# Routed places of a mixture of experts: a table written by scattering transfers, or a sum of one-hot products in a PSUM bank

**Profiler page.** How to read it: one execution, slowest core, us unless ns; L and a number is a source line. 1 busy time by engine, 2 the same in 40 slices (tenths; PEclk the granted TensorE clock), 3 DMA queues, 4 the chain that set the end, 5 groups by cost and what they waited for, 6 DMA issues and landing times. The chain is left out here.

```text
span 1614.2 us, 24615 instructions
## 1 busy us (share of the span) xinstructions
PE 1440.2 (89%) x7002; PEld 1007.9 (62%) x7003; DVE 1024.8 (63%) x2075; ACT 981.4 (61%) x2423; POOL 579.0 (36%) x828
## 2 busy tenths in 40 slices
PE   4689989899898998988789899899999999999986
PEld 4464756557566565654457778666666666666774
DVE  4566767687676877766635642367676766774366
ACT  3578767687676877768633111267676767775333
POOL 2112332323223232231312077245555555553024
PEclk9688999979899797998899999899999999999998
DMA  5553556635556455464344466856867566663856
GB/s 164 66 90 64 112 132 116 142 97 98 127 115 145 98 113 124 77 145 113 133 168 169 172 131 115 188 128 134 240 167 169 110 170 138 132 134 56 296 218 223
DMA packets 115966, 223.15 MB, mean 138 GB/s; under 512 B 26421, under 2 KB 52614, under 8 KB 111944
## 3 DMA queue, kind: packets, MB, share of 16 engines
q1 hardware_dynamic: 96088, 180.08, 43.4%
q0 software_dynamic: 19744, 41.50, 13.5%
HBM read 219.28 MB, written 72.50 MB: 181 GB/s over the span
## 5 line engine op out<-in xcount | busy, mean ns | idle before, releaser
L1582 DVE TENSOR_REDUCE mr<-bank 128x1 f32<-128x512 f32 (+3 forms) x352 | 214.8, 634 | 122.6 <-PE bank L2158 121.3
L1334 ACT ACTIVATE bank<-bank,mr 128x384 f32<-128x384 f32 (+3 forms) x512 | 255.0, 500 | 43.1 <-DVE mr L1582 41.8
L1351 ACT ACTIVATE P<-bank 128x512 f32<-128x512 f32 x320 | 181.3, 595 | 93.8 <-PE bank L2172 92.2
L1916 DVE TENSOR_TENSOR cut<-ring,cut 128x512 fp32r<-128x512 f32 x316 | 197.3, 687 | 54.1 <-ACT cut L1463 50.8
L2087 PE MATMUL bank<-cut,xg 128*128 128x512 f32 x632 | 206.5, 408 | 14.2 <-DVE cut L1916 14.2
L1463 ACT ACTIVATE cut<-ring 128x512 fp32r x316 | 173.6, 623 | 51.2 <-DMA ring<-in_w 49.4
L2156 PE MATMUL bank<-Ks,Qs 96*128 96x384 f32 (+3 forms) x512 | 171.5, 404 | 37.1 <-DMA Qs<-st 18.2
L1980 POOL TENSOR_SCALAR_AFFINE_SELECT P<-P 128x256 f32<-128x256 f32 (+1 forms) x192 | 93.6, 494 | 290.3 <-ACT P L1351 287.8
L2172 PE MATMUL bank<-Qs,Ks 98*128 98x512 f32 x320 | 151.3, 509 | 37.6 <-DMA Qs<-mT 26.5
L2087 PE MATMUL bank<-xt,ws 128*128 128x512 f32 x768 | 182.4, 396 | 0.8 <-DVE hb L1714 0.8
L2070 POOL DMA_INDIRECT z_scratch<-wst,pl x79 | 125.9, 1593 | 136.5 <-ACT wst L1484 120.5
(11 more groups left out here) (234 smaller groups left out, 2555.2 us busy)
## 6 DMA issues: line engine op xcount, KB each, us to landing
ring<-in_w SPq DMA_DIRECT2D x79, 1024.0 KB
ring<-in_w SPq DMA_DIRECT2D x79, 512.0 KB
Qs<-st SPq DMA_DIRECT2D x192, 128.0 KB, 4.7
xt<-xt_scratch SPq DMA_DIRECT2D x32, 512.0 KB, 6.6
xt_scratch<-xt SPq DMA_DIRECT2D x30, 512.0 KB, 3.1
xin<-in_x SPq DMA_DIRECT2D x8, 1024.0 KB, 6.8
rd<-rt_scratch SPq DMA_DIRECT2D x64, 128.0 KB, 2.7
xf<-x_scratch SPq DMA_DIRECT2D x8, 1024.0 KB, 9.7
```

The lines of the kernel that those rows point to most:

```text
L1334: m = e.activation(ps[:, o * k:o * k + k], ps[:, o * k:o * k + k], ACT.Exp, scale=-1.0, bias=mr[:, G % 2, c:c + 1], accum_out=se[:, G % 2, ...
L1351: e.activation(Pt[:, p, :], bank[PA.bank[step]][:, :], ACT.Exp, scale=-1.0).then_inc(s_exp, 1)
L1582: e.tensor_reduce(mr[:, G % 2, 0:16].rearrange("p (h i) -> p h i", i=4)[:, h:h + n, i:i + 1], bank[PA.bank["max", b, p, j]][:, 0:n * k].re ...
L1916: e.tensor_tensor(cut[n % NCUT][:, 1:2, :], ring[:, bass.ds(place, 1), 512 * k:512 * k + 512], cut[n % NCUT][:, 0:1, :], ALU.subtract).the ...
```

**Starting point.**

| | us |
|---|---|
| median of 3 runs | 1620.48 |
| lowest and highest run | 1611.76, 1621.73 |
| the profiled execution | 1615.94 |
| its span | 1614.2 |
| TensorE, matmul, busy | 1440.2 (89%) |
| VectorE busy | 1024.8 (63%) |
| ScalarE busy | 981.4 (61%) |
| GpSimd busy | 579.0 (36%) |

**Task.**

```python
def attention(x, Wq, bq, Wk, bk, Wv, bv, Wo, bo):      # x [8, 512, 512], 16 query heads of 32, 4 key heads
    q, k = rope(x @ Wq.T + bq), rope(x @ Wk.T + bk)
    att = softmax(causal(q @ k.T / sqrt(32)))
    return (att @ (x @ Wv.T + bv)) @ Wo.T + bo

def ffn(x, wa, rg, rgb, rw1, rb1, rw2, rb2, sg, sgb, sw1, sb1, sw2, sb2):
    aff = sigmoid(x @ wa)                               # 16 experts
    topk_p, topk_i = top_k(aff, 2)
    topk_p = topk_p / sum(topk_p)
    combine = sum(one_hot(topk_i, 16) * topk_p[..., None], axis=2)
    # expert: (gelu(x @ g + gb) * (x @ w1 + b1)) @ w2 + b2, D = 512, F = 256
    routed = einsum('bsed,bse->bsd', experts(x, rg, rgb, rw1, rb1, rw2, rb2), combine)
    shared = sum(experts(x, sg, sgb, sw1, sb1, sw2, sb2), axis=2)        # 2 shared experts
    return x + shared + routed

x = x + layernorm(attention(layernorm(x), ...))
x = x + layernorm(ffn(layernorm(x), ...))
```

**Change tried.** The table in DRAM, its 64 scatters, its zeroing and its fetch are gone. In their place, for each of 16 turns of four (tile, choice) pairs: VectorE writes `hot`, the one-hot of the place within a tile of places (4 x 128 elements), and `which`, the one-hot of the tile of places (4 x 80); GpSimd multiplies `which` by three values (the weight's upper part, its remainder, and the token's number less 4096) to `vals` (4 x 3 x 80); TensorE multiplies `hot` by `vals` and sums all 64 products of 240 columns in one bank. VectorE turns the bank into `pl` at the end. The bank is one of the three that "down" uses; the step that fetches the first routed weights moves by one "down" and waits for the last product.

```diff
@@ -19,6 +19,7 @@
 NS = 2 * NT + E - 1
 NSLOT = 5
 NCUT = 6
+NPUT = NT // 2
 GB = 5
 N1 = 4 * GB
 EPS = 1e-5
@@ -565,17 +566,23 @@
             done = n - 3
             yield
 
-    def spread():
-        for t in range(NT):
-            while ("route", 8) not in P.nth:
-                yield
-            P.add("spread", t)
+    def place():
+        while ("route", 8) not in P.nth:
             yield
+        P.on(OU, ("place", 0), "place")
+        for g in range(NPUT + 2):
+            if g < NPUT:
+                P.add("place", g)
+            if g >= 2:
+                P.add("put", g - 2)
+            yield
+        P.add("places", 0)
+        OU.done(P.bank["place", 0])
 
     route, units = router(), shared()
     next(units)
     next(route)
-    interleave((route, 4), (units, 1), (spread(), 3.2))
+    interleave((route, 4), (units, 1), (place(), 2))
     GU, TR, OU = Banks(0, 3), Banks(3, 2), Banks(5, 3)
     for banks in (GU, TR, OU):
         banks.had = ["shared"] * banks.n
@@ -823,7 +829,17 @@
             fl = over("fl", [128, 2816], xg_at)
             io = over("io", [128, 1280], xg_at + 11264)
             io1 = over("io1", [128, 512], ring_at + (NSLOT - 1) * 12288)
-            nd = over("nd", [NS, 128, 2], xg_at + 16384, I32)
+            i128 = over("i128", [128, 128], xg_at + 16384)
+            i80 = over("i80", [128, 80], xg_at + 16896)
+            spare = over("spare", [128, 80], xg_at + 17216)
+            of_slot = over("of_slot", [128, 2 * NT], xg_at + 17536)
+            in_slot = over("in_slot", [128, 2 * NT], xg_at + 17792)
+            put_at = ring_at + (NSLOT - 1) * 12288 + 2048
+            hot = over("hot", [128, 2, 4, 128], put_at, F32R)
+            vals = over("vals", [128, 2, 4, 3, 80], put_at + 4096, F32R)
+            which = over("which", [128, 2, 4, 80], put_at + 11776)
+            got = over("got", [128, 80], put_at + 14336)
+            assert put_at + 14656 <= rest_at
             four = lambda name, at: over(name, [128, 4, 512], at)
             free = mid + 2 * 16384
             zf = [four("zf0", free), four("zf1", free + 8192), four("zf2", low), four("zf3", mid + 16384 * ((NG - 2 - GB) % 2))]
@@ -923,10 +939,13 @@
                 return
             if was in ("rank", "count"):
                 w.wait_ge(rank_dve, 2)
+            elif was == "place":
+                w.wait_ge(pl_dve, 1)
             elif was == "shared":
                 w.wait_ge(h_dve, N1)
                 w.wait_ge(cT_act, N1)
                 w.wait_ge(zs_dve, N1)
+                w.wait_ge(pl_dve, 1)
             elif was[0] == "up":
                 w.wait_ge(h_dve, was[1] + 1)
             else:
@@ -1163,15 +1182,8 @@
                         w.wait_ge(zs_dve, t - 3)
                     e.dma_start(xw[:, t % 4, :], rows_of(XN, t)).then_inc(d_rows[t % 4], 16)
 
-            w.wait_ge(io_pool, 3)
-            w.wait_ge(nd_dve, 1)
-            e.dma_start(PL.rearrange("(n p) c -> n p c", p=128), nd[:, :, :]).then_inc(d_zi, 16)
             for t in range(4):
                 load_rows(t)
-
-            def fetch_places(n, lo, hi):
-                w.wait_ge(d_sc, 32 * NT)
-                e.dma_start(pl[:, lo:hi, :], PL[128 * lo:128 * hi, :].rearrange("(n p) c -> p n c", p=128)).then_inc(d_pl[n], 16)
 
             def pair_free(g):
                 p = PAIR[g]
@@ -1213,10 +1225,6 @@
                     load(GB + 1)
                 elif kind == "up" and n % 4 == 3 and not N1 - 5 <= n < N1:
                     load(n // 4 + 2)
-                elif kind == "spread":
-                    if n == NT - 1:
-                        fetch_places(0, 0, 8)
-                        fetch_places(1, 8, NS)
                 elif kind == "down" and n < N1:
                     w.wait_ge(zs_dve, n + 1)
                     if n == 0:
@@ -1226,10 +1234,11 @@
                     e.dma_start(rows_of(Z, n), zs[:, n % 3, :]).then_inc(d_zs[n % 3], 16)
                     load_rows(n + 4)
                     if n == 8:
-                        w.wait_ge(d_zi, 16)
                         e.dma_start(Z[128 * N1:128 * NT, :].rearrange("(p r) d -> p (r d)", p=128),
                                     XN[128 * N1:128 * NT, :].rearrange("(p r) d -> p (r d)", p=128)).then_inc(d_zi, 16)
-                    if n == N1 - 7:
+                    if n == N1 - 6:
+                        w.wait_ge(put_pe, NPUT)
+                        w.wait_ge(pl_dve, 1)
                         fetch_w(0)
                     if n == N1 - 4:
                         fetch_w(1)
@@ -1480,7 +1489,7 @@
                     if n >= 4:
                         w.wait_ge(d_ys[o], 16 * (n // 4))
                     w.wait_ge(xg_dve, 1)
-                    w.wait_ge(d_pl[n >= 8], 16)
+                    w.wait_ge(pl_dve, 2)
                     e.activation(yo[:, o, :], bank[PM.bank[step]][:, :], ACT.Copy, scale=pl[:, n, 0:1].bitcast(F32)).then_inc(yo_act, 1)
                 elif kind in ("tnorm", "fnorm"):
                     for t in (n,) if kind == "tnorm" else range(4 * n, 4 * n + 4):
@@ -1732,9 +1741,10 @@
             done()
             e.memset(comb3[:, :, :].bitcast(F32), 0.0).then_inc(comb_dve, 1)
             e.tensor_tensor(comb[:, :, :], comb[:, :, :], cmb2[:, :, :], ALU.add).then_inc(comb_dve, 1)
-            e.tensor_copy(wd[:, :, :, 0].bitcast(F32), pw[:, :, :]).then_inc(dve_own, chain.up())
-            w.wait_ge(io_pool, 2)
-            e.tensor_scalar(nd[:, :, 1], nd[:, :, 1], 255, NT * 128, ALU.bitwise_and, ALU.bitwise_or).then_inc(nd_dve, 1)
+            flat_pw = pw[:, :, :].rearrange("p a b -> p (a b)")
+            e.tensor_copy(wr[:, :, 0], flat_pw).then_inc(dve_own, chain.up())
+            done()
+            e.tensor_tensor(wr[:, :, 1], flat_pw, wr[:, :, 0], ALU.subtract).then_inc(dve_own, chain.up())
 
             ca, cb, rk = fl[:, 0:512], fl[:, 512:1024], fl[:, 1024:1536]
             cmp_ = fl[:, 1536:2816]
@@ -1804,7 +1814,14 @@
                         done()
                         e.tensor_reduce(po.rearrange("p (e o) -> p e o", o=1), v3(cmp_[:, 0:512]), AX.X, ALU.add).then_inc(dve_own, chain.up())
                         done()
-                        e.tensor_copy(pos[:, n, :], po).then_inc(route_dve, 1)
+                        e.tensor_copy(pos[:, n, :], po).then_inc(dve_own, chain.up())
+                    ints, both = pos[:, :, :].rearrange("p a b -> p (a b)"), sm[:, 64:128]
+                    done()
+                    e.tensor_scalar(ints, ints, 127, None, ALU.bitwise_and).then_inc(dve_own, chain.up())
+                    done()
+                    e.tensor_copy(in_slot[:, :], ints).then_inc(route_dve, 1)
+                    w.wait_ge(route_dve, 2)
+                    e.tensor_tensor(of_slot[:, :], both, in_slot[:, :], ALU.subtract).then_inc(route_dve, 1)
                 elif j == 9:
                     tend = ta
                     w.wait_ge(io_pool, 8)
@@ -1862,6 +1879,35 @@
                 kind, n = step
                 if kind == "route":
                     route(n)
+                elif kind == "place":
+                    o, u = n % 2, slice(4 * n, 4 * n + 4)
+                    if n == 0:
+                        w.wait_ge(route_dve, 3)
+                        w.wait_ge(io_pool, 2)
+                    if n >= 2:
+                        w.wait_ge(put_pe, n - 1)
+                        w.wait_ge(put_pool, n - 1)
+
+                    def each(v, size):
+                        return v[:, u].rearrange("p (t o) -> p t o", o=1).to_broadcast([128, 4, size])
+
+                    e.tensor_tensor(hot[:, o, :, :], i128[:, :].rearrange("p (o q) -> p o q", o=1).to_broadcast([128, 4, 128]),
+                                    each(in_slot, 128), ALU.is_equal).then_inc(dve_own, chain.up())
+                    done()
+                    e.tensor_tensor(which[:, o, :, :], i80[:, :].rearrange("p (o q) -> p o q", o=1).to_broadcast([128, 4, 80]),
+                                    each(of_slot, 80), ALU.is_equal).then_inc(place_dve, 1)
+                elif kind == "places":
+                    ps = bank[PM.bank["place", 0]]
+                    w.wait_ge(put_pe, NPUT)
+                    w.wait_ge(io_pool, 9)
+                    e.tensor_copy(got[:, :], ps[:, 0:80]).then_inc(dve_own, chain.up())
+                    e.scalar_tensor_tensor(spare[:, :], ps[:, 160:240], 0.0, spare[:, :], ALU.is_equal, ALU.mult).then_inc(dve_own, chain.up())
+                    done()
+                    e.tensor_tensor(pl[:, :, 0].bitcast(F32), ps[:, 80:160], got[:, :], ALU.add).then_inc(dve_own, chain.up())
+                    done()
+                    e.scalar_tensor_tensor(got[:, :], ps[:, 160:240], float(NT * 128), spare[:, :], ALU.add, ALU.add).then_inc(pl_dve, 1)
+                    w.wait_ge(pl_dve, 1)
+                    e.tensor_copy(pl[:, :, 1], got[:, :]).then_inc(pl_dve, 1)
                 elif kind == "up":
                     g, x_, f = unit(n)
```

(48 more changed lines are left out.)

**Effect.** Slower: a run takes 0.85% more time than it did.

| | before | after |
|---|---|---|
| median of 10 runs, us | 1618.74 | 1631.03 |
| lowest and highest, us | 1611.73, 1624.2 | 1628.3, 1639.65 |
| the profiled execution, us | 1615.94 | 1633.65 |
| its span, us | 1614.2 | 1631.9 |
| VectorE busy, us | 1024.8 | 1055.0 |

The ratio of after to before is 1.0085, 95% interval 1.0059 to 1.011: the change costs about 12 us, and the interval leaves 10 to 18. The forecast was 1624, range 1614 to 1633.

What follows compares the result with a forecast made beforehand. The prediction took TensorE as the bound where the change acts, and VectorE for a moment before. Its terms, +8.3 +2 -2.5 = +7.8 us on the profiled 1615.9, gave 1623.7, held to 1624 us, range 1614 to 1633.

Steps and rivals of the forecast that it cites:

- The price of the products: On TensorE beside the shared experts: 64 products of 240 columns at an estimated 0.13 us, 8.3 us with no gap.
- removing the scatters frees next to nothing on the path: From 980 to 1000 us TensorE is full; removing 64 scatters of about 1 us on GpSimd takes nothing off that stretch.
- The gain at the passage: Before the first routed tile's transposes: without the table's fetch, 2.5 us of TensorE's 3.33 us wait come back.
- 2 us more: Routing stall, 920 to 940 us, VectorE the bound: one-hots and small operations, less two products filling part of the gap.
- the new small operations: On VectorE at the routing stall: the small operations that the change adds take about 0.6 us.
- the two turns of one-hots: On VectorE ahead of the rest of the routing: 512 plus 320 elements each, 0.69 and 0.43 us, so 2.2 us.
- The hope that added products would fill part of the stall: At the routing stall, where TensorE idles 2.9 us: two of the added products fill part of the longer gap.
- The strongest case against: Products cost 0.1 us each, partly in gaps; no clock fall at the routed passage gives 5 us more back: 1615.

**Why the prediction was right in direction and range, and too low.**

The kernel took 1631.03 us for 1618.74. The main cause of these 12 us is the 64 added products of 240 columns on TensorE, in a stretch where TensorE is busy 20.00 of 20.00 us. They take 8.0 us on the chain (1.69 for the first eight, 0.90 for each of the seven other groups); doing each of them twice made the stretch from the end of attention to the first routed product 7.3 us longer again, and the whole kernel took 1639.0 us.

Point by point:

- The price of the products, forecast 8.3 us from products of 128 columns held by their weight loads (0.13 us each), was right in size: 8.0 measured. At full clock they cost 0.113 us each, 7.2 in all; the other 0.8 is the low clock of the first eight, which the forecast did not have.
- That removing the scatters frees next to nothing on the path but the passage from the shared experts to the routed tiles was right. With the scatters left out and nothing put in their place that passage became 2.6 us shorter and the routing stall 0.5, and TensorE's turn (from one group of 24 products of the shared experts to the next) stayed at 8.6 us, though the DMA engines had been up to 0.9 busy beside the scatters.
- The gain at the passage, forecast 2.5 us, was right: from the last shared product to the first routed one 7.9 us before, 5.45 after.
- The step that was mis-sized is the stall in which TensorE waits for VectorE's routing: "2 us more" was forecast, and 5.4 came. It is measured between VectorE's operations named `hb`, which finish an "up", one in the midst of the routing and one behind it. Of the 5.4, 0.7 are the new small operations ahead of the first of them (9.6 us before, then 10.3; forecast 0.6). Another 3.2 lie between the two, 12.65 us before and 15.84 after: the two turns of one-hots take 2.2 us, as forecast, and 1.5 more because the one-hot named `which` took 1.97 us in the second turn instead of 0.49, while GpSimd multiplied; 0.5 came back, the stall being 12.11 us in the kernel with the scatters merely left out. With the one-hots begun one turn of the shared experts later the stall was back at 12.16, but the whole kernel took 1632.31 us: 2.4 us of the gain went back at the passage, behind a moved fetch of weights. The last 1.5 us are TensorE at a lower clock as it resumes: its 24 products took 6.63 us for 5.46 and a bias product 0.79 for 0.50.
- Why the clock was low there stays open. The length of the wait does not explain it alone: with the one-hots begun later TensorE waited 1.69 us and its 24 products then took 7.09, and with the scatters left out it waited 1.60 and they took 5.47. All four kernels with the added products resumed at the low clock, and the two without them at the full one.
- The hope that added products would fill part of the stall was wrong for a plain reason: TensorE waited 5.32 us at the bias product of a "down" (L2339, for ScalarE's `cT`, itself behind VectorE's `hb`), which stands in its program ahead of the first group of new products. They started behind it, at 954.95, although GpSimd had written the values of the first two turns by 946.67. So that group was paid in full, and at the low clock: 1.69 us instead of 0.90.
- The other 1.7 us of the 12.6 between the two traces lie ahead of all new one-hots: from VectorE's first operation behind attention to its sum of the fifth "down" the kernel after took 31.5 us, the kernel before 29.8. The granted clock there fell to 0.72 for 5 us in the kernel after and to 0.80 in the one with the scatters left out, and stayed at 1.00 in the trace of the kernel before, all with the same wait of 3.6 to 3.8 us ahead of it. All five other kernels have 31.3 us or more, also the one that lacks the scatters and has nothing new. Whether this is the luck of one trace or something that the change alters was not settled; if it is luck, the change costs nearer 11 us than 12.6 in this stretch.
- The forecast also set its sum on the profiled 1615.9 us and held to 1624, which is only 3.5 us above the median of 1620.48 that it had; on that median the same sum gives 1628.3. The ten runs of the kernel before had a median of 1618.74, so of the 7.3 us between the sum of 1623.7 and the measured 1631.03 2.8 are this choice, and 4.5 the terms. The measured 1631.03 lies in the range with 2 us to spare.

Summed: +8.0 for the products, +5.4 at the stall, +1.7 not explained, -2.5 at the passage make 12.6, where +8.3 +2 -2.5 = 7.8 was forecast. The strongest case against (products in gaps, and no fall of the clock at the passage to the routed tiles) did not come: there is no gap in the full stretch, and at the passage the first twelve routed products took 5.46 us after for 5.45 before, twice the 2.77 that twelve take at full clock.

The Trainium skill states in GPSIMD Engine Reference, section 1 (Specifications), that GpSimd shares its SBUF interfaces with VectorE and contends with VectorE instructions that are in a 2-port perf mode or have two SBUF inputs. By this the trace agrees: `which` has two such inputs, and took 1.97 us beside a product of GpSimd and 0.49 in all sixteen turns once the product was moved away from it. It was not one of the terms of the forecast, and it was worth 1.5 us at a place where VectorE was the bound. Moving the product away from `which` did not win them back: a small comparison behind it took 1.67 us instead of 0.25, and the stall stayed at 15.83 us.

**What to carry to other kernels.**

Before small transfers are replaced by arithmetic, look at which engine is full in that stretch: 64 transfers that kept GpSimd and the DMA engines busy cost 2.6 us at the passage, through late stores, and at most about 0.5 elsewhere; 64 small products on a full TensorE cost 8, and the VectorE work that feeds them lengthened a stall. Work that is added to an engine for "its idle time" has to stand in its program ahead of the instruction that waits: here it stood behind it and was paid in full, 1.69 us for what takes 0.90 at full clock. Moving work off a stall can give the gain back at the next passage: when a fetch of 1.5 MB moved to just ahead of a store, the store took 9.34 us and VectorE waited 4.76, and of 3.7 us gained 1.2 were left at the first routed product.

**What the runs showed of the hardware that was not expected.**

- A two-input operation of VectorE on 128x320 elements took 0.49 us alone and 1.97 us when GpSimd's 128x960 product had begun 0.55 us before it. It works both ways: that product takes 1.79 us alone, and 2.98 where VectorE's 1.48 us comparison of 1280 elements had begun 0.16 us before it. Delaying the product moved the standstill to another operation (0.25 us to 1.67) and left the sum as it was.
- That other operation, a comparison of 16x80 elements with one value per partition, has one tensor as its input. It stood still as well, so two tensors are not needed for it. A reduction of 128x1280 elements, also with one tensor as its input, did not: it took 1.5 us beside GpSimd's product and without it.
- A product of 240 columns with a fresh load of 128x128 costs 0.113 us at full clock, no more than the 0.13 us that 128 columns cost in the mean of the kernel before (some of them at a lower clock), and half of the 0.23 for 512 (5.46 us for 24). At full clock four products of 128 columns took 0.43 us in the kernel before, 0.11 each: from 128 to 240 columns the price hardly changed.
